# Routing spread over nine units of a fused attention and expert kernel, first attention burst two units later

## The edit

The routing is cut into nine pieces behind units 0 to 8, and its pair sums (three operations, by way of a maximum, in place of five) go ahead of the units; GpSimd waits for them before its next weight split. Selection mask and block 1's query and key parts are spread over several units. ScalarE issues the four stores of the initial keys, SyncE no longer does, and the load of weight chunk 2 goes behind the first SiLU. The weighting starts at unit 13 at one a unit, the rows of weights are transposed at unit 12. Block 0's max scores start at unit 13, three a unit, the third behind the up product; the first burst is at unit 21 and block 1's values at 22 and 23. Block 1's max scores and the second burst stay at units 22 and 33.

The diff, cut (an index helper, a semaphore and the store helper's rewording are left out):

```diff
@@ -64,13 +64,13 @@
-    ATT_AT = {19: 0, 33: 1}
-    PARTS_AT = 7
-    COMBINE_AT = 4
-    SELECT_AT = 7
-    HIGH_AT = {0: 1, 4: 2, 9: 3, 13: 4, 17: 5, 21: 6, 25: 7, 28: 8}
-    FIRST_WEIGHTED = 10
-    PACE = ((1, 1), (1, 0, 1), (2,))
+    ATT_AT = {21: 0, 33: 1}
+    PART1_AT, REST_AT, PART2_AT, PART3_AT = (7, 9), (9, 10), (10, 11), 12
+    COMBINE_AT = 8
+    SELECT_AT = (1, 2, 3)
+    HIGH_AT = {0: 1, 4: 2, 8: 3, 13: 4, 17: 5, 22: 6, 25: 7, 28: 8}
+    FIRST_WEIGHTED = 13
+    PACE = ((1,), (1,), (2,))
     BURST_WEIGHTED = 8
     DOWN_LAG = 3
...
@@ -117,12 +117,14 @@
-    V_AT = {5: (0, 0), 6: (0, 1), 20: (1, 0), 21: (1, 1)}
-    ROWS_AT = {10: [("c", 0)], 17: [("m", 0)], 30: [("m", 1)]}
-    MAX_FROM = {9: 0, 22: 1}
-    MAX_STEP = 2
-    MAX_AT = {n + i: (b, MAX_STEP * i, MAX_STEP * (i + 1))
-              for n, b in MAX_FROM.items() for i in range(NT * NG // MAX_STEP)}
+    V_AT = {5: (0, 0), 6: (0, 1), 22: (1, 0), 23: (1, 1)}
+    ROWS_AT = {12: [("c", 0)], 19: [("m", 0)], 30: [("m", 1)]}
+    MAX_FROM = {13: 0, 22: 1}
+    MAX_STEPS = ((3, 3, 3, 3, 3, 1), (2, 2, 2, 2, 2, 2, 2, 2))
+    MAX_EARLY = 2
+    MAX_AT = {n + i: (b, sum(MAX_STEPS[b][:i]), sum(MAX_STEPS[b][:i + 1]))
+              for n, b in MAX_FROM.items() for i in range(len(MAX_STEPS[b]))}
+    late = {n: [] for n in range(UNITS)}
     beside = {n: [] for n in range(UNITS)}
     for n in range(UNITS):
...
@@ -131,10 +133,11 @@
             b, k0, k1 = MAX_AT[n]
-            beside[n] += [("max", b, k) for k in range(k0, k1)]
+            beside[n] += [("max", b, k) for k in range(k0, min(k1, k0 + MAX_EARLY))]
+            late[n] += [("max", b, k) for k in range(k0 + MAX_EARLY, k1)]
         if n in ATT_AT:
             beside[n] += [("s", ATT_AT[n], k) for k in range(2 * SEQ * NQ)]
-    USES = {u: i for i, u in enumerate(u for n in range(UNITS) for u in beside[n])}
+    USES = {u: i for i, u in enumerate(u for n in range(UNITS) for u in beside[n] + late[n])}
     ctx = ExitStack()
...
@@ -465,9 +472,6 @@
-            sp.wait_ge(s_ki, 4)
-            for a in range(NPART):
-                store_rows(ki_dram, kip, a, K_ROWS[a], s_kid)
             store_parts(0, 1, 2)
...
@@ -598,16 +602,17 @@
+            pool.wait_ge(s_rp, 1)
             for n in range(UNITS):
+                if n == COMBINE_AT:
+                    route_parts()
                 if n in HIGH_AT:
                     weights_low(HIGH_AT[n])
...
                     values_cleared()
-                if n == COMBINE_AT:
-                    route_parts()
                 for w in weighted_at[n]:
                     low(w)
-                if n == PARTS_AT + 1:
+                if n == PART3_AT:
                     front_part3(1, 0)
                     front_part3(1, 1)
@@ -884,6 +889,8 @@
                         weigh(b, u)
+                for use in late[n]:
+                    max_scores(use[1], use[2])
                 for d in downs if n not in ATT_AT else []:
                     down(d)
...
@@ -914,6 +921,13 @@
+            def store_key_init():
+                act.wait_ge(s_ki, 4)
+                for a in range(NPART):
+                    for r in K_ROWS[a]:
+                        act.dma_start(ki_dram[:, r, :], repeated(kip, a, r)).then_inc(s_kid, 16)
             def front_high(b):
@@ -989,15 +1003,18 @@
-            def selection():
-                for a in range(3):
-                    rows = slice(a * E, (a + 1) * E)
-                    nc.scalar.activation(one_hot[rows, :], ident[rows, rows], copy).then_inc(s_sel, 1)
+            def selection(step):
+                if step == 0:
+                    for a in range(3):
+                        rows = slice(a * E, (a + 1) * E)
+                        nc.scalar.activation(one_hot[rows, :], ident[rows, rows], copy).then_inc(s_sel, 1)
+                    return
                 act.wait_ge(s_sel, 3)
-                nc.scalar.activation(SEL[:, :].rearrange("p (e y) -> p e y", y=I),
-                                     one_hot[:, :].rearrange("p (e y) -> p e y", y=1)
-                                     .broadcast_to([3 * E, E, I]), copy).then_inc(s_sel, 1)
+                e = slice((step - 1) * E // 2, step * E // 2)
+                nc.scalar.activation(SEL[:, :].rearrange("p (e y) -> p e y", y=I)[:, e, :],
+                                     one_hot[:, e].rearrange("p (e y) -> p e y", y=1)
+                                     .broadcast_to([3 * E, E // 2, I]), copy).then_inc(s_sel, 1)
             def silu(n):
@@ -1038,19 +1055,20 @@
             front_part2(0, 1)
-            load_weights(2)
+            store_key_init()
             front_router()
             highs = []
...
                 silu(n)
-                if n == SELECT_AT:
-                    selection()
-                if n == PARTS_AT:
-                    front_part1(1, 0)
-                    front_part1(1, 1)
-                elif n == PARTS_AT + 1:
-                    front_part2(1, 0)
-                    front_part2(1, 1)
+                if n == 0:
+                    load_weights(2)
+                if n in SELECT_AT:
+                    selection(SELECT_AT.index(n))
+                for i in range(2):
+                    if n == PART1_AT[i]:
+                        front_part1(1, i)
+                    if n == PART2_AT[i]:
+                        front_part2(1, i)
                 for use in beside[n]:
                     if use[0] == "v":
...
@@ -1078,11 +1096,19 @@
-            def link(ins):
+            def signal(ins):
                 chain["k"] += 1
...
+            def signalled():
                 dve.wait_ge(s_dve, chain["k"])
+            def link(ins):
+                signal(ins)
+                signalled()
             def fill_queries(h0, h1):
@@ -1149,54 +1175,74 @@
+            def route_pairs():
+                four = flat(SB_).rearrange("p (g i) -> p g i", i=4)
+                v.tensor_tensor(pairs[:, :, 0:2], four[:, :, 0:2], four[:, :, 2:4], ALU.add)
+                link(v.tensor_tensor(pairs[:, :, 3:5], four[:, :, 0:2], four[:, :, 2:4], ALU.max))
+                v.tensor_tensor(pairs[:, :, 2], pairs[:, :, 3], pairs[:, :, 4], ALU.add).then_inc(s_rp, 1)
             def route_groups():
-                four = flat(SB_).rearrange("p (g i) -> p g i", i=4)
-                first, second = four[:, :, 0:2], four[:, :, 2:4]
-                v.tensor_tensor(pairs[:, :, 0:2], first, second, ALU.add)
-                v.tensor_tensor(pairs[:, :, 2], four[:, :, 0], four[:, :, 1], ALU.add)
-                v.tensor_tensor(pairs[:, :, 3], four[:, :, 2], four[:, :, 3], ALU.add)
-                v.tensor_tensor(pairs[:, :, 4], four[:, :, 0], four[:, :, 3], ALU.add)
-                link(v.tensor_tensor(pairs[:, :, 5], four[:, :, 1], four[:, :, 2], ALU.add))
-                link(v.tensor_reduce(GS[:, :, 0:NGRP], pairs[:, :, :].rearrange("p (t g) i -> p t g i", t=NTA),
+                dve.wait_ge(s_rp, 1)
+                link(v.tensor_reduce(GS[:, :, 0:NGRP], pairs[:, :, 0:3].rearrange("p (t g) i -> p t g i", t=NTA),
                                      AX.X, ALU.max))
-            def route_top_groups():
-                for t in range(NTA):
+            def route_top_groups(t0, t1):
+                for t in range(t0, t1):
                     last = v.max(top[:, t, :], GS[:, t, :])
-                link(last)
-                for t in range(NTA):
+                signal(last)
+            def route_taken_groups(t0, t1):
+                signalled()
+                for t in range(t0, t1):
                     last = v.match_replace(out=GR[:, t, :], in_to_replace=top[:, t, :], in_values=GS[:, t, :],
                                            imm_value=TAKEN)
-                link(last)
+                signal(last)
             def route_group_mask():
+                signalled()
                 link(v.tensor_scalar(GR[:, :, 0:NGRP], GR[:, :, 0:NGRP], TAKEN, None, ALU.is_equal))
                 link(v.tensor_tensor(MS[:, :, :].rearrange("p t (g a) -> p t g a", g=NGRP),
...
                                      .broadcast_to([P, NTA, NGRP, E // NGRP]), ALU.mult))
-                link(v.tensor_scalar(flat(MS), flat(MS), 0.0, None, ALU.add))
+                signal(v.tensor_scalar(flat(MS), flat(MS), 0.0, None, ALU.add))
+            def route_top_experts():
+                signalled()
                 for t in range(NTA):
                     last = v.max(top[:, t, :], MS[:, t, :])
-                link(last)
-            def route_experts():
-                for t in range(NTA):
+                signal(last)
+            def route_taken_experts(t0, t1):
+                signalled()
+                for t in range(t0, t1):
                     last = v.match_replace(out=MR[:, t, :], in_to_replace=top[:, t, :], in_values=MS[:, t, :],
                                            imm_value=TAKEN)
-                link(last)
-            def route_weights():
```

(54 more changed lines are left out.)

## What the kernel has to compute

```python
# x: (32, 256, 128); every core takes 4 sequences. D=128, 16 heads of 8, window 64, 32 experts
def attn(x, Wq, Wk, Wv, Wo, last_k_init, last_v_init):
    q, k, v = ((x @ w.T).reshape(b, l, h, dh) for w in (Wq, Wk, Wv))
    k_pad, v_pad = concat([last_k, k], 1), concat([last_v, v], 1)
    k_win, v_win = k_pad[:, idx], v_pad[:, idx]          # idx[l, w] = l + w
    scores = einsum('blhd,blwhd->blwh', q, k_win) * dh ** -0.5
    out = einsum('blwh,blwhd->blhd', softmax(scores, axis=2), v_win)
    return out.reshape(b, l, d) @ Wo.T

def ffn(h, gate_w, gate_bias, w_gate, w_up, w_down, sh_gate, sh_up, sh_down):
    scores = sigmoid(h @ gate_w.T)                       # 32 experts
    sc = scores + gate_bias
    group_scores = top_k(sc.reshape(-1, 8, 4), 2)[0].sum(-1)
    smask = repeat(mask_of(top_k(group_scores, 4)[1]), 4)
    tki = top_k(where(smask > 0, sc, 0), 8)[1]
    tkw = take_along(scores, tki); tkw = 2.5 * tkw / (tkw.sum(-1) + 1e-20)
    combine = (one_hot(tki, 32) * tkw[..., None]).sum(1)
    g, u = silu(einsum('th,eih->tei', h, w_gate)), einsum('th,eih->tei', h, w_up)
    routed = einsum('tei,ehi->th', g * u * combine[:, :, None], w_down)
    return routed + silu(h @ sh_gate.T) * (h @ sh_up.T) @ sh_down.T

xn = layernorm(x)
return x + attn(xn, ...) + ffn(xn, ...)
```

## The kernel as it stood

| what | value |
|---|---|
| time, median of 3 | 153.3 us |
| profiled execution: time, span of its slowest core | 153.41 us, 151.6 us |
| spans of the eight cores | 149.5 to 151.6 us |
| granted clock, mean of a core | 0.976 (the slowest core) to 0.995 |
| TensorE, VectorE, ScalarE, GpSimd busy | 137.4, 112.6, 89.2, 77.8 us |
| TensorE busy in 36 to 40 and 40 to 44 us | 3.57 and 2.71 us |
| key loads of 384 and of 288 KB, issue to landing | 7.6 and 8.2 us |

### One profiled run, no edit

The page is one execution under the profiler, slowest core; times in us unless marked ns, Lnnn a source line. Parts: engine busy times, 40 slices in busy tenths (PEclk is TensorE's granted clock), DMA queues, the critical chain, the costliest instruction groups (busy, mean ns, idle before and its releaser), DMA issues.

```text
span 151.6 us, 3878 instructions; the slowest of 8 cores (149.5 to 151.6 us)
## 1 busy us (share of the span) xinstructions
PE 137.4 (91%) x1504; PEld 101.7 (67%) x1504; DVE 112.6 (74%) x260; ACT 89.2 (59%) x167; POOL 77.8 (51%) x88
## 2 busy tenths in 40 slices
PE   5999765999679999897999999999999999899981
PEld 5998533678456776574677776777676776677750
DVE  5876999973479988965556996777888956438993
ACT  7648641357973633477776873812625346888920
POOL 7846089352093494377636630553545263566620
PEclk9999997589999999999999999999999999999999
DMA  4999981899799120030004392900200000000003
GB/s 140 184 207 189 333 278 31 176 224 202 181 269 298 33 90 4 0 117 2 4 0 115 88 204 66 225 5 0 56 0 0 0 13 4 0 6 4 0 4 138
DMA packets 20848, 14.75 MB, mean 97 GB/s; under 512 B 6751, under 2 KB 18910, under 8 KB 20830
## 3 DMA queue, kind: packets, MB, share of 16 engines
q1 hardware_dynamic: 19822, 11.95, 33.8%
q10 hardware_dynamic: 1008, 2.56, 6.1%
HBM read 9.27 MB, written 3.77 MB: 86 GB/s over the span
## 4 chain that ended last, share of the span: by engine, by line
PE 67%; DVE 16%; ACT 7%; issue 5%; DMA 2%; SPq 1%; POOL 0%; ACTq 0%; DVEq 0%; POOLq 0%
PE pR L631 8%; PE pR L633 8%; PE pR L632 8%; PE pR L647 6%; PE pC L736 5%; PE pF L699 5%; PE pR L816 5%; PE pO L631 4%; PE pF L793 4%; PE pO L632 4%; PE pO L633 4%; PE pF L682 2%; DVE RD L1261 2%; DMA QS<-MT 2%; DVE NM L1208 2%
## 5 line engine op out<-in xcount | busy, mean ns | idle before, releaser
L542 POOL TENSOR_TENSOR HL<-HID,HH 128x512 fp32r<-128x512 f32 x34 | 43.7, 1285 | 46.8 <-ACT HH L1016 46.8
L1008 ACT ACTIVATE SG<-pR 128x512 f32<-128x512 f32 x34 | 20.3, 597 | 40.6 <-PE pR L633 40.5
L631 PE MATMUL pR<-xh,gu_hi 128*128 128x512 f32 x68 | 30.3, 446 | 5.2 <-DVE HID L1229 3.0
L1239 DVE TENSOR_TENSOR HID<-HID,pC 128x512 f32<-128x512 f32 x32 | 21.9, 683 | 10.5 <-PE pC L736 10.4
L1229 DVE TENSOR_TENSOR HID<-pR,SG 128x512 f32<-128x512 f32 x34 | 23.4, 688 | 8.2 <-PE pR L633 6.5
L633 PE MATMUL pR<-xh,gu_lo 128*128 128x512 f32 x68 | 27.8, 408 | 0.0
L632 PE MATMUL pR<-xl,gu_hi 128*128 128x512 f32 x68 | 27.6, 405 | 0.0
L1208 DVE TENSOR_REDUCE NM<-pF 128x4 f32<-128x512 f32 x32 | 20.7, 685 | 5.5 <-PE pF L699 5.5
L1016 ACT ACTIVATE HH<-HID 128x512 fp32r<-128x512 f32 x34 | 21.4, 629 | 0.3 <-PE pO L633 0.3
L1024 ACT ACTIVATE PT<-pF 128x512 f32<-128x512 f32 x32 | 17.5, 598 | 5.6 <-PE pF L793 5.4
L631 PEld LDWEIGHTS pR<-xh,gu_hi 128*128 128x128 f32 x68 | 13.2, 194 | 10.4 <-issue 4.5
(11 more groups left out here) (140 smaller groups left out, 203.9 us busy)
## 6 DMA issues: line engine op xcount, KB each, us to landing
w_raw<-w_experts ACTq DMA_DIRECT2D x6, 384.0 KB, 4.8
QS<-q_dram SPq DMA_DIRECT2D x4, 384.0 KB, 7.7
KS<-k_dram SPq DMA_DIRECT2D x4, 384.0 KB, 7.6
KS<-k_dram SPq DMA_DIRECT2D x4, 288.0 KB, 8.2
k_dram<-KP SPq DMA_DIRECT2D x4, 256.0 KB, 4.7
w_raw<-w_experts SPq DMA_DIRECT2D x2, 384.0 KB, 7.0
KS<-maskb SPq DMA_DIRECT2D x2, 384.0 KB, 6.5
q_dram<-QP SPq DMA_DIRECT2D x2, 384.0 KB, 4.3
```

The costliest lines, as they stand in the source:

```text
L542: pool.tensor_tensor(HL[:, n % HH_SLOTS, :], HID[:, n % HID_SLOTS, :], HH[:, n % HH_SLOTS, :].bitcast(f32), ALU.subtract).then_inc(s_hl, 1)
L631: nc.tensor.matmul(dst, hi, m_hi, start=start, stop=False)
L1008: nc.scalar.activation(silu_at(n), gate_bank(n)[:, :], ACT.Silu).then_inc(s_sg, 1)
L1239: v.tensor_tensor(h, h, pC[:, :], ALU.mult).then_inc(s_hid, 1)
```

## A guess before measuring

TensorE was taken to bound the kernel, 137.4 of 151.6 us busy. Idling -3.0 +0.5, clock -2.0, 36 to 44 us -1.0, stores +1.2, key wait +1.6: about -2.7 us, giving 150.6 us, range 148.2 to 153.4.

## Timing with the edit

The kernel now needs 5.0% more time.

The changed kernel takes 160.66 us, the median of 5 runs (160.59 to 161.24), against 153.3 us before: a ratio of 1.0503, 95% interval 1.0423 to 1.0584. It is slower by 5%, and the spans show that only some of the cores are. First the eight cores of the profiled execution: span, and mean granted TensorE clock as a share of full speed.

The account below looks back on a forecast made before the run.

Parts of the forecast that it names:

- TensorE's idle time in 20 to 30 us goes: Early hidden products, 20 to 30 us: finer routing brings them sooner; about 3.0 us of idling lost there, 0.5 stays.
- The clock gives back 2.0 us: TensorE in 20 to 30 us, granted clock 0.74: up to 2.6 us lost, 2.0 counted as regained.
- The stated way to the other side: Units up to 12: TensorE waits on SiLU and product chain, clock stays low, 155 us; slower overall had chance 0.13.
- 1.0 us in 36 to 44 us: TensorE's gaps at 36 to 44 us: spreading block 1 parts and selection mask recovers perhaps 1 us.
- The key-init stores on ScalarE cost 1.2 us: Start of ScalarE's order: four key-init stores stand ahead of the sigmoid and first SiLU, costing 1.2 us.
- 1.6 us of waiting for block 1's keys behind the burst: Behind the first burst: keys land about 92.7 us, TensorE wants them near 91; 1 to 2 us new waiting.

## Afterwards

### Why the prediction was wrong

The forecast was 150.6 us, a gain of about 2.7 us; measured were 160.66 us.

**The main cause.** In every one of the five executions of the result, two or four cores, always in neighbouring pairs, ran TensorE at a mean clock of 0.828 to 0.841. In the profiled one the pair stands at 0.81 of full speed from about 24 us to the end, and TensorE is busy 149.0 us there against 134.4 us on a core at full clock, with the same matmuls. The slow pairs took 158.6 to 159.4 us; the other cores took 147.6 to 149.8. The slowest core is the time, so the whole loss of 7.4 us comes from these pairs. Before the change, no core of 52 executions had a mean clock under 0.96.

**What brought it, as far as the runs show.** The finer routing removes TensorE's holes in 20 to 30 us, and with the weighting and the max scores moved back to unit 13, gate and up products run almost unbroken from 20 us to 36 us or more. Three runs bear on it. The finer routing put alone on the kernel before had such a pair in 3 of 12 executions (161.7 to 162.3 us). On another chip (C), with the key-init stores and the load of weight chunk 2 put back where they had been, three of four pairs in the profiled execution had 7 to 15 us at 0.81, from 33 to 37 us on (149.83 us). With one pause of 1.7 us at unit 8 added to that kernel, no core was under 0.993 in ten executions (151.23 us). So on chip C a break in the run keeps the low clock away. ScalarE made the selection mask early in both, so the early mask alone does not bring it. Nor does the unbroken run alone: in the profiled execution of the result six of eight cores ran all but unbroken from 20 to 36 us too and did not fall. What picks the pair is open. In the profiled execution it is the only one in which neither core had a stretch at 1.2 GHz near 20 us, but in another execution cores 0 and 1 had mean clocks of 1.000 and 0.998 and did not fall either.

A page of the Trainium skill, "TensorE: Matmul & The Clock Gate", section "Seeing it yourself", describes a peak-current limit that takes the whole die to 13/16 of TensorE's clock once three cores of it run dense matmuls, and holds while the load lasts. The level agrees with the 0.81 here. The rest does not: here it took two cores and left the other two of the die at full clock, and on chip C it let go after 7 to 15 us with TensorE still busy 4.00 of 4 us; these traces decide.

**What stays open.** The same changed kernel took 151.72 us on chip C, 0.65% less than before, with the low clock gone again after 8 to 15 us. So the size of the loss, and even its sign, depend on the chip. Why the low clock began at 24 us and stayed to the end in the result is not shown: no run removed a part of the change on a chip where the changed kernel itself held 0.81 to the end. That the pause would help there is argued from chip C only. On the chip where the finer routing alone gave its pair in 3 of 12 executions, the changed kernel itself was not run. There the changed kernel with the routing back in lumps, with one pause of 1.8 us near 23 us, and with key-init stores, load and mask put back gave no such pair in 4, 4 and 5 executions, too few beside 3 in 12 to clear or blame a part.

Step by step:

- *TensorE's idle time in 20 to 30 us goes (2.5 us of 3.0).* Right: busy 7.04 of 10 us before, 9.85 and 10.00 after.
- *The clock gives back 2.0 us.* This is the step that failed. It reckoned with two levels of the clock, and took idling as the only thing that lowers it. Instead a third level, 0.81, took pairs of cores, and these ended about 9 us behind the rest. The 1.2 GHz stretches did not go either. Before, six of eight cores had one near 24 us (five of 3.4 us, one of 6.8 us); in the result five of eight had 3.4 us of it near 20 us, and ended at 149.3 to 149.8 us. The stated way to the other side was 155 us, because TensorE would wait too much for a full clock. It named the clock, but the cores that lost the time had TensorE busy 10.00 of 10 us in 20 to 30 us.
- *1.0 us in 36 to 44 us.* About right: TensorE busy 6.28 of 8 us before, 6.94 (core 4) and 7.30 (core 3) after.
- *The key-init stores on ScalarE cost 1.2 us.* Right in kind, too small: stores and load put back together took the kernel from 151.72 to 149.83 us on chip C, 1.9 us. Issuing the four stores took ScalarE's queue 2.8 to 3.5 us, and TensorE's wait before unit 1's up product went from 0.91 to 1.6 to 2.4 us.
- *1.6 us of waiting for block 1's keys behind the burst.* It did not come. TensorE was ready for the keys about when it was expected, 2.7 us after the start of the burst's last matmuls. But the keys were there: they had landed at most 6.1 us after the second load's issue, where the prediction reckoned with 8.2 us. That figure was a median over loads whose landing the trace tells, and these are block 0's alone, issued between 24 and 34 us. Two waits of 0.70 us for ScalarE's value copies stood there in place of the wait for keys.

With the clock of the pairs aside, the sum was still too large. The cores at full clock ended at a median of 148.9 us over the five executions, against 150.1 in the profiled one before, and the slowest of them at 149.8, against 151.6: 1.2 to 1.8 us gained, not 2.7. Chip C, with its short low stretches, gained 0.65%, about 1.0 us.

### What to carry to other kernels

Read the clock and span of each core before any total: the median core of the profiled execution went from 150.1 to 149.45 us, a small gain, and two cores were 9 us late. When a change removes TensorE's last gaps in a long run of full-size matmuls, count on a third clock level as a rival, with a price of its own (here 9 us when it stayed, about 1.3 us for 15 us of it), and measure on more than one chip. A deliberate pause kept the clock up on one chip, but it cost 1.4 us, and it pays only where the low level would last; that it helps there was not run.

### What the runs showed of the hardware

- The level of 0.81 comes and goes by pairs of neighbouring cores (0 and 1, 2 and 3, and so on), which share its length to within 0.01 us: 10.46, 7.86, 15.17 and 15.16 us in one execution of the changed kernel on chip C. At that level gate and up matmuls are 0.27 us apart, not 0.23.
- The 1.2 GHz level is a separate thing, by single cores: after a wait of 1.6 to 2.4 us that ended between 19 and 20.3 us, five cores of the result had 3.4 us of it. Core 5 did and its neighbour, core 4, did not.
- Some of VectorE's small operations stretch while GpSimd works. In the kernel before, the first pair sum, with both inputs in SBUF, took 1.34 us from 19.56 us on, beside GpSimd's weight split, which reads SBUF. A later pair sum took 0.27 us beside GpSimd's clearing of the value tile, which only writes:

```profile
19.46 1.30 POOL L504 TENSOR_TENSOR gu_lo<-w_raw,gu_hi 128x512 fp32r<-128x512 f32 x1 [5.32 <-ACT gu_hi L914]
...
21.45 3.73 POOL L594 MEMSET V<- 128x4352 f32 x1
21.55 0.27 DVE L1157 TENSOR_TENSOR pairs<-SB_ 128x64 f32<-128x64 f32 x1
```

  In the changed kernel, where GpSimd waits for the pair sums, the first took 0.29 us. There the wait moved to the group mask on some cores, which took 0.38 us before:

```profile
21.87 3.74 POOL L598 MEMSET V<- 128x4352 f32 x1
...
24.03 1.63 DVE L1208 TENSOR_SCALAR GR<-GR 128x64 f32<-128x64 f32 x1
```

  It ends with GpSimd's clearing of the value tile (21.87 + 3.74 = 25.61 us). The Trainium skill's page "SBUF — State Buffer", section "🔬 SBUF: two separate sides", says that the two engines share one pair of ports as an exclusive lock, held for a whole instruction, and that VectorE needs it in a two-port mode, or with two SBUF inputs while the GpSimd operation reads SBUF. The two pair sums agree with it; for the group mask, with its one input, that would mean a two-port mode, which no row shows.
